# An eight-layer forward pass on one core: values products ahead of the turns in two of eight attention steps, undrained GpSimd barriers, a later bank wait, two new orders

**Profiler page.** The page is one execution under the profiler, slowest core; times in us unless marked ns, Lnnn a source line. Parts: engine busy times, 40 slices in busy tenths (PEclk is TensorE's granted clock), DMA queues, the critical chain, the costliest instruction groups (busy, mean ns, idle before and its releaser), DMA issues. The chain is left out here.

```text
span 1931.3 us, 46920 instructions
## 1 busy us (share of the span) xinstructions
PE 1542.5 (80%) x16703; PEld 1135.5 (59%) x16703; DVE 1153.2 (60%) x3234; ACT 849.0 (44%) x1633; POOL 569.4 (29%) x782
## 2 busy tenths in 40 slices
PE   5779799999878887789997868788889589431992
PEld 3646566666455665568886545455555389331992
DVE  5755577777467656545653457687877344464344
ACT  2422355565511114434442325466666378201783
POOL 4111011111111112432220321113333446376464
PEclk9979799999989998889997888699998589755996
DMA  4000222222079500000000100222322044121334
GB/s 180 1 1 1 67 58 56 59 57 59 6 229 325 189 1 1 0 3 3 4 3 2 67 1 1 66 66 73 82 70 61 25 113 132 68 88 43 88 92 149
DMA packets 84685, 125.00 MB, mean 65 GB/s; under 512 B 17328, under 2 KB 70576, under 8 KB 82928
## 3 DMA queue, kind: packets, MB, share of 16 engines
q1 hardware_dynamic: 75824, 104.30, 18.5%
q0 software_dynamic: 8640, 17.78, 2.6%
HBM read 67.47 MB, written 55.59 MB: 64 GB/s over the span
## 5 line engine op out<-in xcount | busy, mean ns | idle before, releaser
L1559 DVE TENSOR_REDUCE small<-ps 128x8 f32<-128x1024 f32 (+1 forms) x256 | 312.0, 1224 | 108.8 <-PE ps L1339 70.4
L1482 ACT ACTIVATE scr<-ps 128x1024 f32<-128x1024 f32 x256 | 262.4, 1025 | 212.1 <-PE ps L1314 120.8
L244 POOL TENSOR_TENSOR rstd<-vare,neghalf 128x4 f32<-128x4 f32 (+1 forms) x72 | 63.3, 879 | 414.2 <-DVE vare L223 413.7
L1352 PE MATMUL ps<-scr 128*32 128x256 f32 x2048 | 171.7, 409 | 0.2 <-ACT scr L1482 0.2
L2906 POOL DMA_INDIRECT results<-scr x142 | 136.4, 960 | 98.1 <-DVE scr L2893 49.8
L1301 PEld LDWEIGHTS ps<-scr_r 32*128 32x128 f32 x1024 | 81.3, 193 | 140.0 <-issue 72.6
L2840 PE MATMUL ps<-scr 128*128 128x128 f32 x1136 | 153.0, 279 | 0.0
L1301 PE MATMUL ps<-scr_r 32*128 32x256 f32 x1024 | 134.7, 341 | 22.7 <-ACT scr L1482 12.5
L1332 PE MATMUL ps<-scr_r 32*128 32x256 f32 x1024 | 136.4, 348 | 10.1 <-DMA scr_r<-scr_r 5.6
L2840 PEld LDWEIGHTS ps<-scr 128*128 128x128 f32 x1136 | 141.6, 196 | 0.0
L2886 DVE TENSOR_TENSOR scr<-ps,scr 128x256 f32<-128x256 f32 x142 | 60.3, 425 | 130.3 <-ACT scr L2877 124.7
(11 more groups left out here) (416 smaller groups left out, 3495.7 us busy)
## 6 DMA issues: line engine op xcount, KB each, us to landing
scr_r<-scr_r SPq DMA_DIRECT2D x512, 64.0 KB
rows_m<-kinds SPq DMA_DIRECT2D x8, 2064.0 KB, 30.1
rows_f<-kinds SPq DMA_DIRECT2D x8, 2064.0 KB, 73.7
scr<-results SPq DMA_DIRECT2D x32, 256.0 KB
scr<-rows_m SPq DMA_DIRECT2D x71, 64.5 KB
scr<-rows_f SPq DMA_DIRECT2D x71, 64.5 KB
scr<-in_l3m SPq DMA_DIRECT2D x1, 3072.0 KB, 9.9
results<-scr POOLq DMA_INDIRECT x142
```

The costliest lines, as they stand in the source:

```text
L244: pool.tensor_tensor(k.rstd[:, 0:self.J], k.vare[:, 0:self.J], k.neghalf[:, 0:self.J], ALU.pow).then_inc(self.e["rstd_ready"].sem, 1)
L1352: ins = pe.matmul(ps[32 * r:32 * r + 32, 6, col:col + 256], Vp[:, c % 2, 4 * kt + r, at:at + 32], PT[:, g % 2, r, kt * 256:kt * 256 + 256] ...
L1482: act.activation(PT[:, g % 2, 2 * x:2 * x + 2, :], ps[:, 4:6, :], ACT.Exp).then_inc(e["prob_ready"].sem, 1)
L1559: dve.tensor_reduce(nf[:, half, 0:blocks, at:at + 2].rearrange("p q a -> p a q"), ps[:, 2 * (p % 2):2 * (p % 2) + 2, :].rearrange("p a (q ...
```

**Timings so far.**

| what | value |
|---|---|
| time, median of 3 runs | 1925.83 us (1912.32 to 1933.3) |
| the profiled execution's own time | 1933.14 us |
| its span in the profile | 1931.3 us |
| TensorE busy | 1542.5 us, 80% |
| VectorE busy | 1153.2 us, 60% |
| ScalarE busy | 849.0 us, 44% |
| GpSimd busy | 569.4 us, 29% |
| mean granted TensorE clock | 0.883 |

**Computes.**

```python
# L0 attention: linear attention, 16 heads of 8, sequences of 256
q, k = elu(q) + 1, elu(k) + 1
out = (q @ (k.T @ v)) / (q @ k.sum + 1e-6)
# L1 attention (causal) and the attention within L3: softmax, 16 heads of 8, 16 sequences of 256
out = softmax(q @ k.T * scale + mask) @ v @ Wout
# L1 feed-forward: 16 experts of hidden size 32, four per row, and a shared one of 256
h = silu(x @ gate) * (x @ up) * combine[row, expert];  y = h @ down
# L2 feed-forward: ternary weights
y = gelu(x @ W1 + b1) @ W2 + b2
# L3: two mixtures of 8 experts (hidden size 256), two per row
y = sum(weight[row, e] * (silu(x @ Wg[e]) * (x @ Wu[e])) @ Wd[e] for e in top2(row))
```

**Modification.** Six edits. `Kernel.run`: in three calls of `add_phase`, which cover four phases (the attention that sorts, both sorted expert mixtures, and the phase between them), GpSimd adds to the barrier's semaphore without a drain. `space`, one small power operation of GpSimd ahead of the last four sends of a dispatch, is gone. `TwiceNorm` (the L2 feed-forward layer) normalises three blocks behind in place of two. In the linear attention the keys and values stand ahead of the turn of the earlier block on TensorE, and the keys' features ahead of the copy of the turned outputs on ScalarE. In the routed feed-forward layer TensorE waits for bank 6 only after the gate and up products. In the softmax attentions the values product stands ahead of the turns in steps 0 and 2.

```diff
--- before.py
+++ after.py
@@ -180,7 +180,11 @@
             if name in ph:
                 ph[name](eng)
             if n < len(self.phases) - 1:
-                eng.drain().then_inc(self.phase_end, 1)
+                if name in ph.get("landed", ()):
+
+                    eng.sem_inc(self.phase_end, 1)
+                else:
+                    eng.drain().then_inc(self.phase_end, 1)
 
                 if name == "sp" and "sp_late" in ph:
                     ph["sp_late"](eng)
@@ -305,7 +309,7 @@
 class TwiceNorm(Norm):
 
 
-    lag = (1, 1, 2)
+    lag = (1, 1, 3)
 
     def __init__(self, k, bank, scale, shift, once):
         super().__init__(k, 4, bank, scale=scale, shift=shift)
@@ -539,10 +543,9 @@
                 sums(it - 1)
             if there(it):
                 queries(it)
+                keys_values(it)
             if there(it - 2):
                 turn(it - 2)
-            if there(it):
-                keys_values(it)
             if there(it - 1):
                 uses(it - 1)
             if there(it - 2):
@@ -564,13 +567,13 @@
         for it in range(NBLK + 3):
             if there(it):
                 feature(it, eq, rq, ps[:, 0, :], "q_ready", "q_read", "phq_ready")
+                four = lambda ap: ap.rearrange("p (b t c) -> p b t c", b=2, t=2)
+                feature(it, four(ek), four(rk), kpart(0), "kv_ready", "k_read", "phk_ready")
             if there(it - 2):
                 wait(act, "o_turned", it - 2)
                 wait(act, "proj_ready", it - 3)
                 act.activation(oT, ps[:, 6, :], ACT.Copy).then_inc(e["oT_kept"].sem, 1)
             if there(it):
-                four = lambda ap: ap.rearrange("p (b t c) -> p b t c", b=2, t=2)
-                feature(it, four(ek), four(rk), kpart(0), "kv_ready", "k_read", "phk_ready")
                 wait(act, "prod_ready", it - 1)
                 act.activation(vb[:, :, 0:128].rearrange("p (b t) c -> p b t c", b=2), kpart(128),
                                ACT.Copy).then_inc(e["v_ready"].sem, 1)
@@ -708,12 +711,6 @@
             else:
                 if begun(it):
                     pe.wait_ge(e["h_ready"].sem, e["h_ready"].at(it - 1, chunks - 1 + c))
-            if c < routed:
-                if c:
-                    pe.wait_ge(e["spread_read"].sem, e["spread_read"].at(it, c))
-                else:
-                    if begun(it):
-                        pe.wait_ge(e["spread_read"].sem, e["spread_read"].at(it - 1))
             x = k.XT[:, bass.ts(it, BLK)]
             s = 2 * (c % 2)
             ins = pe.matmul(ps[:, s, :], gate[:, c * P:(c + 1) * P], x, start=True, stop=True)
@@ -722,6 +719,10 @@
             ins.then_inc(e["gu_ready"].sem, 1)
             if c < routed:
                 pe.wait_ge(e["widened"].sem, e["widened"].at(it, c + 1))
+                if c:
+                    pe.wait_ge(e["spread_read"].sem, e["spread_read"].at(it, c))
+                elif begun(it):
+                    pe.wait_ge(e["spread_read"].sem, e["spread_read"].at(it - 1))
                 for j in range(4):
                     ins = pe.matmul(ps[:, 6, j * P:(j + 1) * P], wide[:, it % 2, c, j * P:(j + 1) * P],
                                     k.w["const"]["ident"], start=True, stop=True)
@@ -765,7 +766,7 @@
                 ln.pe_route(pe, it)
         if lag:
 
-            staged_by((2,), (0,), pe, NBLK, lambda it, stages: body(it, lambda s: stages() if s == 0 else None), late)
+            staged_by((3,), (0,), pe, NBLK, lambda it, stages: body(it, lambda s: stages() if s == 0 else None), late)
         elif routed:
             written_out(pe, NBLK, body, late, 2)
         else:
@@ -811,7 +812,7 @@
         if route:
             route.act(act)
         if lag:
-            staged_by((2,), (0,), act, NBLK, lambda it, stages: body(it, lambda s: stages() if s == 0 else None), late)
+            staged_by((3,), (0,), act, NBLK, lambda it, stages: body(it, lambda s: stages() if s == 0 else None), late)
         else:
             def open_it():
                 act.wait_ge(consts.e["consts_made"].sem, consts.e["consts_made"].at(0))
@@ -1426,6 +1427,10 @@
                                 start=True, stop=True)
             ins.then_inc(ln.e["logits_ready"].sem, 1)
 
+        def values_of(b, s):
+            if has(b if s > 1 else b - 1):
+                values(*((b, s // 2 - 1, s % 2) if s > 1 else (b - 1, 3, s)))
+
         for b, s in steps:
             c, p = nat_of(b, s)
             for turn in range(5):
@@ -1433,6 +1438,8 @@
                     turned_scores(b, s, turn)
                 if has(c):
                     scores(c, p, turn)
+            if s in (0, 2):
+                values_of(b, s)
             if s == 1 and b >= 0 and has(b + 2):
                 project_next(b + 2)
             if s == 2 and has(b):
@@ -1461,8 +1468,8 @@
                 pe.wait_ge(e["proj_read"].sem, e["proj_read"].at(b - 1))
                 pe.wait_ge(ln.e["logits_read"].sem, ln.e["logits_read"].at(b - 2))
                 sort.rank(pe, routed(b), count)
-            if has(b if s > 1 else b - 1):
-                values(*((b, s // 2 - 1, s % 2) if s > 1 else (b - 1, 3, s)))
+            if s not in (0, 2):
+                values_of(b, s)
         if sort:
             pe.wait_ge(sort.e["places"].sem, sort.e["places"].at(NBLK - 2))
         ln.pe(pe, BATCH - 1)
@@ -1611,7 +1618,7 @@
             sort.share(dve)
 
     front(Opening(project, high, low, heads_out))
-    k.add_phase(pool=pool, pe=pe, act=act, dve=dve, sp=sp)
+    k.add_phase(pool=pool, pe=pe, act=act, dve=dve, sp=sp, landed=("pool",) if sort else ())
 
 
 def conv_taps(dve, c, x, cw, cb):
@@ -2688,17 +2695,11 @@
         b, e, o = NBLK - 1, self.e, self.once
         pool.wait_ge(e["places"].sem, e["places"].at(b))
         self.send(pool, b, 0)
-        self.space(pool)
         pool.wait_ge(o["second_named"].sem, o["second_named"].at(0))
         for j in range(4):
             t = 4 * b + j
             pool.indirect_dma_start(self.rows, bass.IndirectOffsetOnAxis(ap=self.place[:, 1, t:t + 1], axis=0),
                                     self.twin[:, j, :], None).then_inc(self.sent[2 + b % 2].sem, 16)
-
-    def space(self, pool):
-
-        two = self.k.two
-        pool.tensor_tensor(two[2][:, 0, :], two[1][:, 0, :], self.k.neghalf[:, 0:4], ALU.pow)
 
     def send(self, pool, b, n, tiles=range(4)):
         for t in tiles:
@@ -2908,7 +2909,7 @@
         for j in range(SORTED - OUT, SORTED):
             landed(pool, j)
 
-    k.add_phase(sp=sp, pe=pe, act=act, dve=dve, pool=pool)
+    k.add_phase(sp=sp, pe=pe, act=act, dve=dve, pool=pool, landed=("pool",))
 
 
 class Gathered:
@@ -2995,13 +2996,11 @@
                 pool.wait_ge(d.e["named"].sem, d.e["named"].at(b - 1))
                 d.send(pool, b - 1, 0)
             if 0 <= b - 2 < NBLK:
-                if b == NBLK + 1:
-                    d.space(pool)
                 pool.wait_ge(d.e["second_named"].sem, d.e["second_named"].at(b - 2))
                 d.send(pool, b - 2, 1)
         d.all_sent(pool)
 
-    k.add_phase(sp=sp, dve=dve, pe=pe, act=act, pool=pool)
+    k.add_phase(sp=sp, dve=dve, pe=pe, act=act, pool=pool, landed=("pool",))
 
 
 def phase_last_rows(k, g, out):
```

**Outcome.** Faster: a run takes 4.2% less time than it did.

| | time, us | against the kernel before |
|---|---|---|
| before, 4 runs beside the new kernel | 1929.57 (1912.32 to 1936.49) | |
| new kernel, 4 runs | 1845.43 (1843.58 to 1847.87) | 0.9578, 95% interval 0.9511 to 0.9644 |
| new kernel again, other chip, 4 runs | 1848.07 (1846.49 to 1850.53) | 0.960, interval 0.9562 to 0.9637, before 1923.44 |

The new kernel is 4% faster, 75 to 84 us.

A forecast was written before the change was run, and what follows sets the result against it. No single engine was taken to bound the whole, so savings were added by stage: 15 + 1 + 3 + 10 + 8 + 1 = 38 us off 1925.8 gives 1888, leaned to 1891 us for overlap, range 1872 to 1910.

The forecast's parts named there:

- The barriers: Four barriers: three long GpSimd drains gone saves 15 us, the fourth 1, the power operation with gaps and its twin 3.
- The rival on the barriers: After the barriers: undrained GpSimd still owes its 5 to 6 us, which reappears at its next instruction; no separate chance given.
- The later norm: Feed-forward norm: tail longer by one normalisation, against VectorE waits for GpSimd's chain saved; zero net.
- The later bank wait: Routed feed-forward: gate product runs during TensorE's 21.9 us wait for bank 6; 10 us saved, as similar waits follow.
- The linear attention: Linear attention stage: 1 us won.
- The sorting attention: Second softmax attention: values matmuls fill TensorE's 12.9 and 7.2 us idle before transposes; 5 us saved.
- the second halving: Softmax attentions: after counting half the idle time as fillable, nothing is won where scores follow the exponentials' pace.
- The causal attention: Causal softmax attention: values matmuls ahead of the turns fill TensorE's idle gaps; 3 us saved.

**Why the prediction was wrong.**

The direction was right: the forecast was a saving of about 35 us (1891 us), and 75 to 84 us were measured (1848.1 and 1845.4 us). The main cause of the measured outcome is not one edit but five that add up, each in its own stage: alone they saved 19.0 us (barriers), 15.9 (later norm), 14.7 (later wait for the bank), 19.4 (values ahead of the turns) and 4.7 us (linear attention), 73.7 together. The forecast took 38 us for the five and leaned to 35. Four of its terms were too small: the later norm by 15.9 us, the attentions' values by 11.4 us, the bank's wait by 4.7 us and the linear attention by 3.7 us. The two large misses are a wait that was never priced, and idle time halved once too often in a sum that has no term for the clock.

- **The barriers, forecast at 19 us: right in size, in part by luck.** The forecast took 16 us for the drains and 3 us for two small power operations of GpSimd. With these alone the kernel took 1908.3 us against 1927.3. The three stages that had ended in long drains shortened by 5.9, 5.9 and 4.4 us, and 1.1 us came back in the last one, 15.2 us in all. With the drains alone gone, and the power operations kept, these stages lost no less, 15.6 us, and the stage between the mixtures took the same 113.2 us, so the power operations were worth nothing there that can be seen. The total then fell by 12.8 us only (1911.7 against 1924.5); in the profiled executions these two kernels differ in the sorting attention, 330.1 against 321.8 us, with 94.6 against 76.0 us at the lower clock. Being on the chain of waits did not make the power operation worth its 1.04 us plus gaps.
- **The rival on the barriers, that GpSimd owes the drain's time later: refuted.** The stages behind did not grow by 5 to 6 us, and GpSimd's first operation in the stage between the mixtures starts 7.9 us after the barrier, once VectorE has made its input (8.5 us before the change).
- **The later norm, forecast at zero: the worst miss.** The forecast set a longer tail against "VectorE waits for GpSimd's chain" and never read how long those were. VectorE waited 30.1 us of that stage's 90.8, about 4 us in each of eight blocks. With the later norm alone the stage took 76.7 us and the kernel 1911.4 us against 1927.3. The longer tail is one block's normalisation, paid once; the wait was paid eight times.
- **The later bank wait, forecast at 10 us: mechanism right, size wrong.** The forecast counted half of the 21.9 us for which TensorE stood before the gate product, in the belief that other waits of similar size follow. Alone the edit shortened the stage by 17.4 us, and the kernel took 1912.6 us against 1927.3. A wait for VectorE did follow, before the spread of the combine weights, but it is small: 5.3 us in the whole stage.
- **The linear attention, forecast at 1 us, gave 7.7 us in its stage**, 1 us a block, with 80.6 us against 88.3 (4.7 us in the kernel's median). The forecast had no row for it. The turn waits for a division on VectorE, and the next block's keys stood behind it; with TensorE's order alone the stage took 79.6 us, and TensorE's idle time ahead of the turn fell from 15.8 to 6.7 us.
- **The sorting attention, forecast at 5 us, gave 21.7 in the profiled execution with the values' order alone** (the kernel's median, with the causal attention's share, fell by 19.4 us). Two steps failed. The forecast halved the 20.1 us of idle time for the places that can be filled and halved it again for scores that follow the exponentials' pace; at the full clock the order is worth 1.3 us in two sequences, 34.5 to 33.2 us, about 10 us in all, so the second halving was wrong. And it priced a gap by its own length, with no term for TensorE's clock. In the kernel before the clock fell to 1.2 GHz four times within this stage, for 3 to 10 us each, where TensorE had gaps of 1.2 us; with the low stretches at the stage's start and end 98.7 us passed at that level, against 56.6 us with the new order, all of them at start and end. One useless matmul of 0.67 us in each such gap, with all orders as before, removed the four stretches, held the pace at 34.5 us in place of up to 35.5, and the kernel took 1918.8 us against 1924.5. With the values ahead of the turns in step 0 alone, which fills these gaps, the stretches vanish too; with step 2's alone they stay (103.0 us low). What is left of the 19.4 us after 10 us of order and 1.7 us in the causal attention, about 8 us by this estimate, is the clock; the filler won back 5.7 us.
- **The causal attention, forecast at 3 us, gave 1.7 us.** The clock there stood at 0.96 before, and TensorE had only 2.7 us of idle time before its maxima's transposes in 270 us, where the sorting attention had 12.9 in 275.

The Trainium skill, in "TensorE: Matmul & The Clock Gate", section "What's actually happening", says that the array's clock has two levels and that "activity releases the throttle". By that rule the trace agrees: the filler, activity without a result, kept the higher level.

Two readings stay open. The sorting attention starts with 17 to 31 us at the lower clock, and how many varies between kernels whose sorting attention is the same: 30.9 us before and 21.1 us with the filler, with a first pair of sequences of 37.4 and 34.3 us. What decides this was not found out. And the profiled execution of before (1933.1 us) lay above its medians (1923 to 1930 us), while the same stage, unchanged, took 323.5 us in place of 330.8 us in the kernel with the later bank wait alone; so up to 7 us of the 23.6 us by which the stage differed between the two profiled executions can be chance.

**What to carry to other kernels.**

For every engine of a stage that a change touches, read the waits in total and their count per block before pricing it at zero: a wait of 4 us that recurs in every block outweighs a tail that is paid once. Look for a wait that stands in front of work that does not need it: here TensorE stood 21.9 us ahead of a product that could have run, and with the wait moved down the stage was 17.4 us shorter. A gap on TensorE in a dense stage can cost more than its length where the granted clock falls behind it; look for short low stretches, and test with a filler matmul. And before a stage's length in one profiled execution is put down to an edit, compare it with the same stage in kernels that did not touch it: here the sorting attention, unchanged, took from 323.5 to 331.7 us.

**What the runs showed of the hardware.**

In the steady part of the sorting attention TensorE's granted clock fell for 3 to 10 us at a time although it was busy for 30 of every 34.5 us, with one gap of 1.2 us among them (it fell behind four of the six gaps); with these gaps filled and those of up to 0.8 us left it stayed at 1.00 throughout that part. At the end of the two mixtures and of the stage between them a drain of GpSimd took 5.3 to 5.8 us, though its last indirect transfer had already landed and nothing else was under way on it. A plain increment in its place took 0.05 us, and the three stages with the one behind them were 15.6 us shorter. At the end of the sorting attention the same drain took 1.0 us, and why these differ was not found out.
